# Set 1's first layer with tokens on partitions, against hidden units on partitions

### Which function is being tuned?

```python
x = x + einsum('bct,bcd->bdt', x, w0[adapter])                 # layer 0: w0 is 8 x 32 x 32
def lora(x, W, A, B):                                           # per sequence: its adapter's A and B
    return x @ W + (x @ A[adapter]) @ B[adapter]
gate = lora(x, Wg, Ag, Bg)                                      # 256 -> 1024
up   = lora(x, Wu, Au, Bu)                                      # 256 -> 1024
h    = silu(gate) * up
x = x + lora(h, Wd, Ad, Bd)                                     # 1024 -> 256
```

### Which lines change?

Only set 1 (groups 4 to 7) changes. Its first layer runs by groups with the tokens on partitions: x1's halves are the stationary operands, and W's the moving ones, 512 hidden units at a time, so that a group has two parts (eight parts in all). The input ranks are made by groups too. With tokens of four sequences on partitions, DVE copies each sequence's own ranks out of PSUM twice, turns them, and ACT and DVE split them. B's rows for the group's four adapters are gathered by transfers that ACT issues; of each row, one copy is rounded and one becomes the rest, so that 4 x 16 x 2 rows fill the 128 partitions, and the ranks' product takes two matmuls (rounded ranks, their rest) for the three before. h then has tokens on partitions. DVE transposes it in 32x32 blocks; one transfer writes it to DRAM (in the output's area) and four read it back with hidden units on partitions, for seven of the eight parts; the last part is turned by four fp32 transposes on TensorE. Only behind that is h rounded by ACT and its rest made by DVE. On TensorE `down` of groups 1 to 4 stands inside set 1's first layer, one ahead of each group's two parts, and all of layer 0 of set 1 stands behind `down` of group 0. x1's blocks of set 1 go through DRAM in five transfers (four out, one back) in place of twenty. The diff is cut to its core.

```diff
     AD_AT = [6, 7]
-
-    L0_AFTER = {0: (4, 5), 1: (6, 7)}
-    RANKS_AFTER = 2
+    Q = 2
+    QT = KK // Q
+    PARTS = Q * (G - GU)
+
+    AHEAD = {GU: 1, GU + 1: 2, GU + 2: 3, GU + 3: 4}
...
+        def h_rows(i):
+
+            z = i % 2 if i < PARTS - 2 else 1
+            return out.rearrange("(z s) c d -> z (s c d)", z=G // 2)[GU // 2 + z].rearrange(
+                "(p e) -> p e", p=P)
+
+        def part_cols(q):
+            return slice(q * QT, (q + 1) * QT)
+
+        def xa_ps(g):
+            return (spare_ps, side_ps)[g % 2][:, 0:2 * P]
+
+        hT_last_ps = spare_ps[:].rearrange("p (t n) -> p t n", t=QT)
...
+            def write_h(i):
+
+                sp.wait_ge(h_blk_ready, i + 1)
+                if i >= 2:
+                    sp.wait_ge(h_in[i - 2 if i < PARTS - 2 else i - 1], 16 * SG)
+                sp.dma_start(h_rows(i), h_blk(i)).then_inc(h_out[i], 16)
+
+            def read_h(i):
+
+                sp.wait_ge(h_out[i], 16)
+                if i >= 2:
+                    sp.wait_ge(hT_lo_ready, KK + i - 1)
+                for b in range(SG):
+                    sp.dma_start(h_back[b * C:(b + 1) * C, i % 2].rearrange("p t (a j) -> p t a j", a=SG),
+                                 h_rows(i).rearrange("(a i) (t b j) -> b i t a j", a=SG, t=QT, b=SG)[b]
+                                 ).then_inc(h_in[i], 16)
...
-                gather_bd(g + GU)
-                store(g)
-                for n in L0_AFTER.get(g - 1, ()):
-                    read_x1(n)
-                for n in L0_AFTER.get(g, ()):
-                    write_x1(n)
+            gather_bd(GU)
+            gather_bd(GU + 1)
+
+            sp.wait_ge(x1_blk_ready, G)
+            for a in range(SG):
+                sp.dma_start(out_tok[GU:G].rearrange("g (b i) (a e) -> a i g b e", b=SG, a=SG)[a],
+                             x1_blk[a * C:(a + 1) * C].rearrange("p g b j k -> p g b (j k)")).then_inc(x1_out[GU], 16)
+            store(0)
+            sp.wait_ge(x1_out[GU], 16 * SG)
+            sp.dma_start(x1_tok[:, GU:G], out_tok[GU:G].rearrange("g p d -> p g d")).then_inc(x1_tok_in[GU], 16)
+            sp.wait_ge(x1_tok_in[GU], 16)
             for g in range(GU, G):
+                i = Q * (g - GU)
+                write_h(i)
+                read_h(i)
+                store(AHEAD[g])
+                if i + 1 < PARTS - 1:
+                    write_h(i + 1)
+                    if g < GU + 2:
+                        gather_bd(g + 2)
...
+            def rx_hi(g):
+                act.wait_ge(rxT_ready, g - GU + 1)
+                act.activation(xt_hi[:, :, group(g)], rxT[:], ACT.Copy).then_inc(rx_hi_ready, 1)
+
+            def gather_b(g):
+
+                if g == GU:
+                    act.wait_ge(b_lo_ready, KK)
+                else:
+                    act.wait_ge(b_grp_ready, 2 * (g - GU))
+                for s, n in enumerate(adapters(ENG.Activation, g)):
+                    act.dma_start(b_rows[s * C:(s + 1) * C],
+                                  B_all[bass.ds(n, 1), :, 0:2 * I].rearrange("a r i -> (a r) i")).then_inc(b_grp_in, 16)
+
+            def b_round_group(g):
+
+                act.wait_ge(b_grp_in, 16 * SG * (g - GU + 1))
+                if g < GU + 2:
                     act.wait_ge(gate_done, KK)
                     act.wait_ge(up_done, KK)
-                act.activation(xt_hi[:, m].rearrange("p (h t) -> p h t", h=2), xt[:, :, m], ACT.Copy
-                               ).then_inc(xt_hi_ready, 1)
+                else:
+                    act.wait_ge(up_done, KK + Q * (g - GU - 1))
+                for m in range(2):
+                    act.activation(b_grp[g % 2][:, m].rearrange("p (c t) n -> p c t n", t=T),
+                                   b_rows[:, m * I:(m + 1) * I].rearrange("p (c n t) -> p c t n", c=NC, t=T),
+                                   ACT.Copy, scale=sign_lo[:]).then_inc(b_grp_hi_ready, 1)
...
+            def back_hi(i):
+
+                g = GU + i // Q
+                act.wait_ge(down_done, g - GU + 1)
+                if i < PARTS - 1:
+                    act.wait_ge(h_in[i], 16 * SG)
+                    ps = h_back[:, i % 2]
+                else:
+                    act.wait_ge(h_turned, 1)
+                    ps = hT_last_ps
+                act.activation(hT_hi[:, part_cols(i % Q), group(g)], ps, ACT.Copy).then_inc(hT_hi_ready, 1)
...
+                x1_hi(g)
+            gather_b(GU + 1)
+            ad_round(2)
+            final(0)
+            bd_round(2)
+            rx_hi(GU)
+            for g in range(GU, G):
+                d, i = AHEAD[g], Q * (g - GU)
+                rank_hi(d)
                 if g + 1 < G:
-                    ad_round(g + 1)
...
-                    ranks_hi_of_set1(1)
-                final(g - 1)
-                if g + 1 < G:
-                    bd_round(g + 1)
-
-            for g in range(1, GU):
-                second_layer(g)
-            rank_hi(GU - 1)
-            final(GU - 1)
-            for j in range(KK, J):
-                silu(j)
-                if j == KK:
-                    ad_round(GU + 1)
-                    bd_round(GU + 1)
-                hidden_hi(j)
-            for g in range(GU + 1, G):
-                second_layer(g)
+                    b_round_group(g + 1)
+                silu(KK + i)
+                ad_round(d + 2)
+                final(d)
+                bd_round(d + 2)
+                if g + 2 < G:
+                    gather_b(g + 2)
+                silu(KK + i + 1)
+                if g == G - 1:
+                    back_hi(i - 2)
+                    back_hi(i - 1)
+                else:
+                    rx_hi(g + 1)
+                    if g > GU:
+                        back_hi(i - 2)
+                        back_hi(i - 1)
+            d = AHEAD[G - 1] + 1
+            rank_hi(d)
+            ad_round(d + 2)
+            back_hi(PARTS - 2)
...
-            def rank_in_of_set1():
-
-                ps = (spare_ps, side_ps)
-                pe.wait_ge(x1_blk_ready, GU)
-                pe.wait_ge(x1_hi_ready, G)
-                pe.wait_ge(x1_lo_ready, G)
-                for m in range(2):
-                    for k in range(K):
-                        a, rest = (a_[:, m, k].rearrange("p r n -> p (r n)") for a_ in (a_hi, a_lo))
-                        pe.matmul(ps[m][:], a, xs_hi[:, k], start=(k == 0), stop=False)
-                        pe.matmul(ps[m][:], a, xs_lo[:, k], start=False, stop=False)
-                        mm = pe.matmul(ps[m][:], rest, xs_hi[:, k], start=False, stop=(k == K - 1))
-                    mm.then_inc(xt_done, 1)
+            def rank_in_own(g):
+
+                if g >= GU + 2:
+                    pe.wait_ge(rx_ready, g - GU - 1)
+                else:
+                    pe.wait_ge(x1_blk_ready, GU)
+                pe.wait_ge(x1_hi_ready, g + 1)
+                pe.wait_ge(x1_lo_ready, g + 1)
+                ps = xa_ps(g).rearrange("p (m r n) -> p m r n", m=2, n=N)
+                for k in range(K):
+                    pe.matmul(ps, xs_hi[:, k, group(g)], a_hi[:, :, k], start=(k == 0), stop=False)
+                    pe.matmul(ps, xs_hi[:, k, group(g)], a_lo[:, :, k], start=False, stop=False)
+                    mm = pe.matmul(ps, xs_lo[:, k, group(g)], a_hi[:, :, k], start=False, stop=(k == K - 1))
+                mm.then_inc(xa_done, 1)
...
+            def main_own(i, m):
+
+                g, ts = GU + i // Q, part_cols(i % Q)
+                ps = (gate_ps, up_ps)[m][i % 2][:].rearrange("p (t n) -> p t n", t=QT)
+                if i >= 2:
+                    pe.wait_ge((silu_ready, h_ready)[m], KK + i - 1)
+                else:
+                    pe.wait_ge(x1_blk_ready, G)
+                for k in range(K):
+                    pe.matmul(ps, xs_hi[:, k, group(g)], w_hi[:, m, ts, k], start=(k == 0), stop=False)
+                    pe.matmul(ps, xs_hi[:, k, group(g)], w_lo[:, m, ts, k], start=False, stop=False)
+                    pe.matmul(ps, xs_lo[:, k, group(g)], w_hi[:, m, ts, k], start=False, stop=False)
+
+            def ranks_own(i, m):
+
+                g, q = GU + i // Q, i % Q
+                ps = (gate_ps, up_ps)[m][i % 2][:].rearrange("p (t n) -> p t n", t=QT)
+                if i % Q == 0:
+                    pe.wait_ge(rx_hi_ready, g - GU + 1)
+                    pe.wait_ge(b_grp_ready, 2 * (g - GU) + m + 1)
+                rows = b_grp[g % 2][:, m, part_cols(q)]
+                pe.matmul(ps, xt_hi[:, m, group(g)], rows, start=False, stop=False)
+                if i % Q == 0:
+                    pe.wait_ge(rx_lo_ready, g - GU + 1)
+                pe.matmul(ps, xt_lo[:, m, group(g)], rows, start=False, stop=True
+                          ).then_inc((gate_done, up_done)[m], 1)
+
+            def turn_last():
+
+                pe.wait_ge(h_ready, KK + PARTS)
+                pe.wait_ge(ident_ready, 1)
+                for t in range(QT):
```

(243 more changed lines are left out.)

54 lines of the change are left out of this document (19 added, 35 removed).

### Where does the old version spend its time?

One profiled execution on the slowest core, in us unless ns is written; L12 is line 12 of the kernel. 1 busy time (PEld: TensorE's weight loads), 2 busy tenths in 40 slices (PEclk: granted clock), 3 DMA queues, 4 the chain that ended last, 5 costly groups with the idle time before them and its releaser, 6 DMA issues.

```text
span 114.8 us, 1982 instructions
## 1 busy us (share of the span) xinstructions
PE 110.7 (96%) x591; PEld 97.8 (85%) x591; DVE 63.5 (55%) x148; ACT 49.8 (43%) x106; POOL 22.9 (20%) x75
## 2 busy tenths in 40 slices
PE   6999999999999999999999999999999999999990
PEld 6899888888888889999999888888888889999980
DVE  3687974596497757559594344342242343425531
ACT  4193585654866572435453272422342242333220
POOL 5685000170000042250632007000000000020240
PEclk9999999999999999999999999999999999999999
DMA  3989994896134442003235234100000000001102
GB/s 81 344 269 289 291 230 63 202 319 177 51 72 87 120 105 65 0 0 80 57 98 125 58 91 126 57 0 0 0 6 0 0 0 0 0 0 46 49 6 91
DMA packets 17932, 10.48 MB, mean 91 GB/s; under 512 B 9986, under 2 KB 17282, under 8 KB 17922
## 3 DMA queue, kind: packets, MB, share of 16 engines
q1 hardware_dynamic: 17634, 10.10, 33.1%
q10 hardware_dynamic: 288, 0.26, 0.7%
HBM read 8.26 MB, written 2.10 MB: 90 GB/s over the span
## 4 chain that ended last, share of the span: by engine, by line
PE 54%; issue 34%; POOL 3%; DVE 3%; POOLq 1%; DVEq 1%; ACT 1%
PE y_ps L672 4%; PE y_ps L671 4%; PE y_ps L670 4%; PE gate_ps L616 4%; PE gate_ps L618 4%; PE gate_ps L622 4%; PE up_ps L616 4%; PE up_ps L622 4%; PE up_ps L618 4%; POOL out_sb L383 3%; PE gate_ps L557 2%; PE up_ps L632 1%; PE up_ps L631 1%; PE gate_ps L632 1%; PE gate_ps L631 1%
## 5 line engine op out<-in xcount | busy, mean ns | idle before, releaser
L851 DVE TENSOR_TENSOR sg<-up_ps,sg 128x512 f32<-128x512 f32 x16 | 11.1, 692 | 25.7 <-PE up_ps L633 21.8
L461 ACT ACTIVATE hT_hi<-sg 128x512 fp32r<-128x512 f32 x16 | 10.1, 631 | 22.8 <-DVE sg L851 22.8
L670 PE MATMUL y_ps<-wdx,hT_hi 128*128 128x320 f32 (+1 forms) x64 | 19.8, 309 | 0.0
L671 PE MATMUL y_ps<-wdx,hT_hi 128*128 128x320 f32 (+1 forms) x64 | 19.7, 307 | 0.0
L672 PE MATMUL y_ps<-wdx,hT_lo 128*128 128x320 f32 (+1 forms) x64 | 19.7, 308 | 0.0
L373 POOL COPY ad_grp<-ad_raw 128x128 f32 x32 | 9.6, 343 | 45.1 <-DVE wdx L837 33.1
L455 ACT ACTIVATE sg<-gate_ps 128x512 f32<-128x512 f32 x16 | 9.6, 599 | 10.1 <-PE gate_ps L633 7.8
L855 DVE TENSOR_TENSOR hT_lo<-sg,hT_hi 128x512 fp32r<-128x512 f32 x16 | 10.9, 681 | 4.9 <-ACT hT_hi L461 4.9
L383 POOL TENSOR_TENSOR out_sb<-out_sb,x_tok 128x256 f32<-128x256 f32 x7 | 5.2, 740 | 41.0 <-ACT out_sb L473 41.0
L671 PEld LDWEIGHTS y_ps<-wdx,hT_hi 128*128 128x128 f32 x64 | 12.1, 188 | 0.1
L670 PEld LDWEIGHTS y_ps<-wdx,hT_hi 128*128 128x128 f32 x64 | 12.0, 188 | 0.1
(11 more groups left out here) (133 smaller groups left out, 204.8 us busy)
## 6 DMA issues: line engine op xcount, KB each, us to landing
w_raw<-in_Wg SPq DMA_DIRECT2D x4, 256.0 KB, 5.0
w_raw<-in_Wu SPq DMA_DIRECT2D x4, 256.0 KB, 5.4
b_raw<-in_B_all SPq DMA_DIRECT2D x8, 128.0 KB, 4.5
w_raw<-in_Wd SPq DMA_DIRECT2D x2, 512.0 KB, 5.9
bd_raw<-in_B_all SPq DMA_DIRECT2D x32, 32.0 KB, 1.7
out_dram<-x_blk SPq DMA_DIRECT2D x32, 32.0 KB, 1.6
x_tok<-out_dram SPq DMA_DIRECT2D x8, 128.0 KB, 2.2
out_dram<-out_sb SPq DMA_DIRECT2D x8, 128.0 KB, 1.7
```

Source lines behind the costliest of these rows:

```text
L461: act.activation(hT_hi[:, j % KK], sg[:, j % 2], ACT.Copy).then_inc(hT_hi_ready, 1)
L670: pe.matmul(ps, hT_hi[:, t, group(g)], hi, start=(start and t == ts[0]), stop=False, skip_group_check=True)
L671: pe.matmul(ps, hT_hi[:, t, group(g)], lo, start=False, stop=False, skip_group_check=True)
L851: dve.tensor_tensor(sg[:, j % 2], up_ps[j % 2][:], sg[:, j % 2], ALU.mult).then_inc(h_ready, 1)
```

### How long did it take before?

| What | Value |
|---|---|
| time, median of 3 runs (lowest to highest) | 117.56 us (117.0 to 117.58) |
| the profiled execution: its own time, and its span | 116.56 us, 114.8 us |
| granted TensorE clock, mean of the span | 0.998 |
| PE busy | 110.7 us (96%), 591 instructions |
| PEld busy | 97.8 us (85%) |
| DVE busy | 63.5 us (55%), 148 instructions |
| ACT busy | 49.8 us (43%), 106 instructions |
| POOL busy | 22.9 us (20%) |
| transfers | 17932 packets, 10.48 MB, of which 9986 packets are under 512 B |

### What was expected?

TensorE was taken to bound the kernel throughout; -3.6 us of rank products, +0.9 of transposes and +1.5 of waiting gave -1.2 us, with 0.3 us put aside for small waits: 116.7 us, range 115.0 to 119.2.

### Did it help?

The edit cost 9.3% of the run time.

| | before | after |
|---|---|---|
| time, median | 117.40 us (116.54 to 117.58) | 128.23 us (127.57 to 133.27) |
| ratio, with its 95% interval | | 1.0931 (1.0883 to 1.0978) |
| profiled execution: time, span | 116.56 us, 114.8 us | 130.35 us, 128.6 us |
| granted clock in it | 0.998 | 0.934 |

The change makes the kernel 9.3% slower.

A forecast was written before the change was run, and what follows sets the result against it.

The forecast's parts named there:

- a round of slack: Set 1's rounds, about 11.7 us of TensorE each: h's way through DRAM was claimed to have a round to spare.
- The saving: Set 1's first layer: rank products need two matmuls for three, 16 of 48 gone at 0.225 us, 3.6 us less.
- The last part's transposes: Last part of h in set 1: four fp32 transposes added on TensorE, at most 0.93 us.
- The new wait at the start of set 1: TensorE wants the gate bank at 53.1 us, VectorE frees it at 54.65; a wait of some 1.5 us.
- The way to a slower time: Set 1: B's operations at 0.67 us delay rank residues, TensorE waits over 1 us in three rounds, near 119.5 us; slower 0.3.
- B's four operations: VectorE, each round of set 1: four new 512-element operations, about 2.7 us at back-to-back pace, 5 us at the slow one.

### Why was the prediction wrong?

The prediction was 116.7 us with a range of 115.0 to 119.2; the kernel took 128.23 us, against 117.40 before.

**The main cause is h's way through DRAM, paced by the SP queue.** h now has its tokens on partitions and is turned by a write and four read-backs for each of seven parts (two parts for each group, numbered from 0), all issued by SP in order, with the waits, the stores and the B-down gathers between them. With the way left out the kernel took 119.16 us (1.0169 of before); with one read-back of four kept it took 120.19 us (1.0276). So 8.9 of the 10.9 us hang on it, and 7.7 of them on three read-backs of each part. In the trace of the changed kernel an issue of a read-back took 0.63 us, the four of a part 2.6 to 3.1 us, and a part had to wait for the landing of a write, and at the end for that of the part before it. Part 1 came 17 us after it had been turned, part 6 about 12 us. TensorE waited 2.5 and 3.6 us, and behind both waits its granted clock stood near 0.5 (1.2 GHz) for 3.3 and 7.7 us.

**The step that failed** is the sentence that h's way through DRAM has a round of slack. It was put down without a sum over the queue, and the forecast had no term for this way, nor one for the lower clock behind a wait. The slack was counted to the matmuls that use h; the first consumer is the rounding on ScalarE, and it stands in the queue before the rank residues of another group (the turned ranks, rounded, and their rest, which the second layer's rank product needs). So part 1, ten microseconds early for its matmuls, still held TensorE up for 2.5 us. For part 6 there was no slack at all: it landed at 115.2 us, and TensorE had waited for 3.6 us when it went on at 116.8.

The Trainium skill, "DMA: Bandwidth & Descriptors", "Two DMAs through the same engine are not ordered", says that a DMA which reads what another wrote has to be issued behind a wait on the first one's semaphore, on the issuing engine. The kernel is built so, and its trace shows what these waits took on SP, 11.7 us in all; no run here leaves them out. The Trainium skill, "DMA: Bandwidth & Descriptors", "Issuing engines are not separate DMA queues", calls the sequencer's time to start a DMA usually small beside the DMA. Here one issue of 0.63 us was a quarter of the read-back's landing of 2.5 us, and the four of a part together took as long as it; for this case the measurement decides. No run here issued the read-backs from another engine.

**The saving** was put at 3.6 us, sixteen 512-column matmuls fewer at 0.225 us. That pace held (two of them took 0.45 us in the changed kernel's chain), but no run shows the saving by itself. With h's way left out, B's gathers, roundings and rests left out for three of the four groups, and x1's turns moved ahead of the adapter rests, the kernel took 114.94 us, 0.9839 of before. That is 1.9 us less; the later end of set 0's first layer (0.6 us), the transposes (0.35 us) and small waits (0.5 us the longest) go against the rest.

**The last part's transposes** were put at 0.93 us at most, what eight fp32 matmuls of 128 columns took. The four, of 128 columns each, took 0.35 us.

**The new wait at the start of set 1** was foreseen at the right place, and put at 1.5 us; it was 2.4. TensorE came to it 0.75 us later than worked out (53.85 us), and VectorE had turned x1 1.55 us later (56.2 us). The delay of VectorE is ScalarE's: its issue of four gathers of B's rows took 1.92 us and stood before the rounding of group 2's adapters, for which VectorE idled 1.65 us. Taking the wait away alone gains nothing that shows: with x1's turns moved ahead of the adapter rests of group 2 the ratio was 1.0885 (1.0797 to 1.0973), since 1.8 us came back as a wait on rank residues directly behind it.

**The way to a slower time** that the prediction named was in part right. It was that VectorE's in-order queue, with B's operations, delays the rank residues, ending near 119.5 us, which is above the range that it gave. They did come late: without h's way and with x1's turns moved ahead the kernel still took 118.81 us, 1.4% more than before, and without B's work for three groups 3.5 us less. But B's four operations ran at the fast pace, 2.74 us together, not at the slow one. The forecast for that pace was 2.7 us; its own row, 0.40 us for 256 elements, would give 3.2 us by proportion for four of 512, so that the working behind the figure is not shown. The delay is what stands in front on both engines, ScalarE's 1.8 us of issue and 2.3 us of rounding included, which the prediction did not count. So even if h's way cost nothing, the change as it stands would not have paid.

**What stays open.** Whether it is the issue of the read-backs or their traffic that mattered more was not parted by a run. The traces speak for the issue: a read-back landed in 2.5 us (median) as one of four and in 2.3 us where it was alone, while three issues take 1.9 us. Cutting the traffic of B's gathers for three groups alone left 127.80 us. In the profiles of the change and its variants set 0's first layer ended 0.6 to 1.0 us later than before, for which no cause was sought.

### What carries over to other kernels?

Where a step moves from matmuls to a round trip through DRAM, sum the whole turn on the issuing queue, issue time of each transfer and landings that a later issue waits for included, and compare it with the time TensorE takes between two such steps. Slack has to be counted to the first instruction that waits, in the order of its engine's queue, not to the matmul that uses the data: what is early for TensorE can still block what stands behind it on ScalarE and VectorE. A saving on the busiest engine has to be held against each of the in-order engines that feed it; here the 3.6 us of matmuls that were to be saved stand against 3.5 us that B's work for three groups cost.

### What was not expected of the hardware?

The issue of a transfer differed much with its form: 0.34 to 0.57 us for six of the seven writes of a part (256 KB, whole rows; the seventh took 2.27 us), 0.63 us for a read-back of 64 KB in runs of 128 B, and 0.44 to 0.48 us for a gather of 256 KB on ScalarE, which did nothing else meanwhile.

TensorE's clock did not fall behind every wait of the same length. With one read-back of four kept, TensorE waited 2.7 us at the start of set 1, and from 1.5 us behind that wait its granted clock was 0.50 (1.2 GHz) for 3.4 us. Behind the 2.5 us at the same place in the kernel without h's way, the same kind of stretch shows 1.00:

```profile
56.50:64.00 7.50, 7.49 (x34) 6.24 (x35) 6.15 (x15) 4.54 (x8) 0.34 (x1) 1.00 0.67 160
```

It was 1.00 too behind 2.5 us where B's gathers were cut, and 0.67 for 4.5 us behind the 2.4 us in the changed kernel's own trace. So a wait's price on TensorE can be its own length, or about twice that: behind the 3.6 us before the last group the clock was at 0.50 until the last matmuls, 3.9 us more.
